# Casting two staged weight pieces from fp32 to bf16 with GpSimd-issued on-chip transfers instead of VectorE and ScalarE

**Trace summary.** How to read it: one execution, slowest core, us unless ns; L and a number is a source line. 1 busy time by engine, 2 the same in 40 slices (tenths; PEclk the granted TensorE clock), 3 DMA queues, 4 the chain that set the end, 5 groups by cost and what they waited for, 6 DMA issues and landing times.

```text
span 257.6 us, 4890 instructions; the slowest of 8 cores (257.1 to 257.6 us)
## 1 busy us (share of the span) xinstructions
PE 232.2 (90%) x1702; PEld 140.5 (55%) x1702; DVE 203.1 (79%) x433; ACT 171.2 (66%) x333; POOL 55.1 (21%) x69
## 2 busy tenths in 40 slices
PE   0139999999999999999999999999999989989893
PEld 0024434444364658787534497588885556545562
DVE  2489999966679999599778999795678887988812
ACT  1499998896497986257767798782016555554661
POOL 3415075022100053322202300335140400000000
PEclk9985988888888888888888888888899999999999
DMA  7999640222313020102000002129900697000000
GB/s 178 271 306 273 208 145 25 78 45 41 61 23 81 3 85 23 62 0 81 0 3 0 3 18 66 32 57 126 104 0 13 118 114 75 3 3 24 1 3 23
DMA packets 13973, 17.85 MB, mean 69 GB/s; under 512 B 2870, under 2 KB 11894, under 8 KB 13686
## 3 DMA queue, kind: packets, MB, share of 16 engines
q1 hardware_dynamic: 12796, 16.48, 28.3%
q0 software_dynamic: 1152, 1.05, 2.6%
HBM read 12.25 MB, written 0.29 MB: 49 GB/s over the span
## 4 chain that ended last, share of the span: by engine, by line
PE 77%; DVE 9%; ACT 8%; DMA 3%; issue 1%; SPq 0%
PE mm L1781 14%; PE mm L1803 13%; PE mm L1869 7%; PE mm L1815 7%; PE bank_y L2053 4%; PE bank_s L2128 4%; DMA arena_c<-in_w_gate_up 3%; DVE hacc L1389 3%; PE mm L1832 3%; PE bank_s L2034 3%; PE bank_y L2056 3%; PE mm L1883 3%; ACT xs_mem L481 2%; PE bank_t L1762 2%; PE bank_y L1988 2%; PE bank_y L1977 1%
## 5 line engine op out<-in xcount | busy, mean ns | idle before, releaser
L1781 PE MATMUL mm<-xnT,win 128*128 128x512 f32 x80 | 44.0, 701 | 0.0
L1803 PE MATMUL mm<-xparts,wguT 128*128 128x512 f16 x128 | 34.7, 436 | 0.0
L1781 PEld LDWEIGHTS mm<-xnT,win 128*128 128x128 f32 x80 | 17.1, 222 | 20.0 <-issue 19.9
L1803 PEld LDWEIGHTS mm<-xparts,wguT 128*128 128x128 bf16 x128 | 13.6, 108 | 19.5 <-issue 19.4
L910 ACT ACTIVATE arena_b<-arena_b,dtok 128x128 f32<-128x128 f32 x64 | 20.1, 399 | 0.0
L820 POOL TENSOR_TENSOR arena_d<-arena_d 128x256 f32<-128x256 f32 x7 | 8.1, 1162 | 55.2 <-ACT arena_d L1191 55.2
L1389 DVE CUSTOM_DVE_ANT_0 hacc<-mm,mask 128x512 bf16<-128x512 f32 x25 | 16.7, 682 | 2.4 <-PE mm L1883 2.4
L1614 DVE TENSOR_TENSOR h<-hsil,mm 128x512 f32<-128x512 f32 x16 | 10.9, 684 | 9.6 <-PE mm L1803 5.9
L1869 PE MATMUL mm<-wo,arena_b 128*128 128x256 f32 x64 | 18.3, 443 | 0.0
L1815 PE MATMUL mm<-wpT,arena_c 128*128 128x256 bf16 x128 | 17.5, 305 | 0.0
L2128 PE MATMUL bank_s<-xs_mem,arena_c 128*32 128x128 f32 (+3 forms) x384 | 15.8, 255 | 1.8 <-DVE zs_mem L1708 0.8
(11 more groups left out here) (269 smaller groups left out, 563.7 us busy)
## 6 DMA issues: line engine op xcount, KB each, us to landing
arena_b<-acum_d SPq DMA_DIRECT2D x8, 512.0 KB, 5.2
arena_c<-in_w_gate_up SPq DMA_DIRECT2D x2, 1024.0 KB, 11.1
arena_a<-arena_a SPq DMA_DIRECT2D x12, 128.0 KB, 5.8
arena_b<-arena_a SPq DMA_DIRECT2D x12, 128.0 KB, 7.1
win<-in_W_in SPq DMA_DIRECT2D x1, 1312.0 KB, 16.5
x<-in_u SPq DMA_DIRECT2D x2, 512.0 KB, 7.1
arena_a<-in_w_proj SPq DMA_DIRECT2D x1, 1024.0 KB, 19.3
arena_c<-h POOLq DMA_DIRECT2D x8, 128.0 KB, 2.3
```

The costliest lines, as they stand in the source:

```text
L1781: last = nc.tensor.matmul(bank_of(tile)[0:cols, :], g.win[:, k, c0:c0 + cols], g.xnT[:, k, :], start=(k == 0), stop=(k == KD - 1))
L1803: last = nc.tensor.matmul(bank_of(tile), g.wguT[:, k, col:col + P], part[:, k, :], start=(k == 0 and part is g.xhi), stop=(k == KD - 1 and ...
```

**Old kernel.**

| what | value |
|---|---|
| time, median of 2 runs | 259.98 us (259.72 to 260.25) |
| the profiled execution's own time | 259.42 us |
| its span, slowest core | 257.6 us (8 cores: 257.1 to 257.6) |
| TensorE matmul busy | 232.2 us (90%) |
| VectorE busy | 203.1 us (79%) |
| ScalarE busy | 171.2 us (66%) |
| GpSimd busy | 55.1 us (21%) |
| chain that ended last | TensorE 77%, VectorE 9%, ScalarE 8%, DMA 3%, issue 1% |

**Reference program.**

```python
# x: [2, 1024, 256]; two layers, each with an attention-like and a feed-forward branch
xn = _layernorm(x)
x = x + _L0_attn_ref(xn, ...) + _L0_ffn_ref(xn, w_gate_up, w_proj)
...
def ternary_quant(w_fp32, g=64):
    w = w_fp32.astype(jnp.bfloat16)                  # the cast that the change moves
    w_g = w.reshape(-1, g)
    scale = jnp.clip(jnp.mean(jnp.abs(w_g), axis=-1, keepdims=True), 1e-08, None)
    q = jnp.clip(jnp.round(w_g / scale), -1, 1)
    w_hat = (q * scale).reshape(w.shape)
    return w + jax.lax.stop_gradient(w_hat - w)

def _L0_ffn_ref(x, w_gate_up, w_proj):
    gate, up = jnp.split(x @ ternary_quant(w_gate_up).T, 2, axis=-1)
    hn = rms_norm(_silu(gate) * up)
    return hn @ ternary_quant(w_proj).T
```

**Modification.** The bf16 copies of pieces 1 and 2 are no longer made by a VectorE instruction and a ScalarE instruction. GpSimd waits for the load of piece 2 and then issues two transfers from SBUF to SBUF that cast on the way, between its work on the low part of the first span (`low_turned(0)`) and `value_bias`. A transfer adds 16 to its semaphore, so the wait in `straight_through` is for 16 there. Piece 0 stays with VectorE.

```diff
-    def to_bf16(act, p):
-
-        act.wait_ge(ld_gu[p], 16)
-        nc.scalar.copy(wb[p], stage[p]).then_inc(wb_ready[p], 1)
+    def to_bf16_sent(pool, p):
+
+        pool.wait_ge(ld_gu[p], 16)
+        nc.gpsimd.dma_start(wb[p], stage[p]).then_inc(wb_ready[p], 16)
...
@@ straight_through
-        engine.wait_ge(wb_ready[p], 1)
+        engine.wait_ge(wb_ready[p], 16 if p else 1)
...
@@ gpsimd
             low_turned(0)
+            pool.wait_ge(setup.ld_gu[2], 16)
+            for p in range(1, 3):
+                setup.to_bf16_sent(pool, p)
             setup.value_bias(pool)
...
@@ scalar
             take_conv(0, 5)
-            setup.to_bf16(act, 2)
             setup.small_loaded(act)
...
@@ vector
             setup.straight_through(dve, nc.vector, 0)
-            setup.to_bf16_early(dve, 1)
             setup.keep(dve, 1)
```

**Forecast.** TensorE was taken to bound the kernel from 36 us, ScalarE's evacuations and means to pace it before. Removed casts gain about 0 and added transfers cost about 0, slightly more to lose: 260.1 us, range 259.2 to 261.8.

**Effect.** The kernel now needs 0.98% more time.

The time went from 259.86 us (median of 13 runs, 259.57 to 260.27) to 262.62 us (median of 14 runs, 261.03 to 264.65). The ratio is 1.0098, with a 95% interval of 1.0066 to 1.0131: 1.0% slower, outside the range of 259.2 to 261.8 us. The ratio is taken from the fast runs alone, the medians from all of them, so the two differ a little.

What follows compares the result with a forecast made beforehand.

Steps and rivals of the forecast that it cites:

- The two removed casts gain about 0: Between 22 and 40 us: VectorE's 1.22 us and ScalarE's 2.00 us casts turn into waiting; path gain about 0.
- VectorE's 1.2 us: VectorE's removed cast at 22.23 us: ends as longer waiting for TensorE before its second gated product, 1.43 us already.
- piece 1's copy lands at 31 to 34 us: Transfers issued near 27 to 28 us, after piece 2's load, were estimated to take 4 to 7 us.
- VectorE waits 0 to 1 us: VectorE reads piece 1's copy near 33.6 us without its cast; wait 0 to 1 us against about 1.2 us gained.
- the scaling from the small transfers: Existing casting transfers, a quarter the size, land in 2.3 us; four times the data beside other loads gives 4 to 7.
- The decay loads may move by a microsecond: Decay loads queued behind piece 2's copy may move by a microsecond, against ScalarE's 3.2 us of room.
- ScalarE has 3.2 us of room for that delay: ScalarE, around its removed cast and tap sum: 3.2 us of room against decay loads moving by a microsecond.
- The rival for the slower side: VectorE stands about 10 us on piece 1's copy, some 4 us hide, kernel near 266 us; over 2% slower: 0.08.

**Why the prediction was wrong.**

The main cause: the two casting transfers occupy the 16 DMA engines for 5.2 us (20.8% of the 25 us between 20 and 45 us) and push back a store and loads that ScalarE waits for. SyncE stores a small table of running sums to DRAM and loads it back over all partitions as the decay rows, the input of ScalarE's decay exponents; behind these exponents ScalarE empties the PSUM bank of the first "z" tile, which TensorE needs for its first gate tile. On the slowest core ScalarE's first decay exponent started at 44.10 us instead of 39.25, it emptied the first "z" bank only at 52.6 us, and TensorE stood 3.2 us ahead of the first gate tile. With the two transfers added to the kernel before and both engine casts kept, it took 262.81 us beside 260.03; with both casts taken away and nothing sent, 259.73 us.

1. **The two removed casts gain about 0: right for the time.** With the casts gone and no transfer the time was 259.73 us beside 260.03. On the slowest core ScalarE's idle time ahead of its tap sum, for which it waits on TensorE, was 2.99 us instead of 1.19, as forecast. VectorE's 1.2 us were to end as a longer wait ahead of its second gated product, and that missed: the wait stayed at 1.43 us.

2. **Issued near 27 to 28 us and 4 to 7 us under way, piece 1's copy lands at 31 to 34 us (28 plus 7 would make 35), and VectorE waits 0 to 1 us: the landing came out by two errors that cancel.** On the slowest core the two transfers were issued at 26.0 and 26.8 us and landed 7.7 and 9.9 us later; over the eight cores piece 1 took 7.5 to 8.6 us and piece 2 9.2 to 10.3. So the scaling from the small transfers (2.3 us for a quarter of the data) gave too short a time, and the earlier issue made up for it. VectorE waited 0.24 us on the slowest core, and up to 1.4 us on another, which is beside the point.

3. **The decay loads may move by a microsecond: the step that failed.** No row stood behind that size. The loads were issued at a median of 38.64 us over the eight cores instead of 34.55, 4.1 us later. The prediction counted the DMA engines only as a delay of the new transfers and not the new transfers as a delay of everything behind them: the engines were already 0.84 busy from 22 to 30 us, so 5.2 us of added work had to come out at the other end. It came out in two places. On the slowest core most of it was in SyncE's queue: a small load took up to 2.21 us to issue instead of 0.43, and the store was started 2.95 us late; from the store to the loads it took another 1.55 us more. Over the eight cores the second part was the larger: the median store started 1.7 us later (on three cores it started earlier), and the median time from its start to the loads' grew by 3.6 us.

4. **ScalarE has 3.2 us of room for that delay: mis-sized too.** The 3.2 us were the 1.2 us of idle time and the 2.0 us of the removed cast. But the cast had run while the decay rows were still on their way: on the three cores where ScalarE was seen to wait for them before the change they came at 39.2 to 39.7 us, 0.2 to 0.9 us after the cast had ended. With the cast kept and both transfers added, ScalarE did it from 36.65 to 38.67 us and then idled for 6.36 us. Removing the cast gave no room for a late load. What room there was can be read off the cores, of the change and of the kernel with the transfers added: those whose exponents began by 41.7 us cost TensorE nothing, and those from 42.2 us on cost it 0.7 us and more; from 39.3 us that is about 2.4 us, at a granted clock of 0.87 to 0.88. A delay of 1.7 us in the issue of the loads (piece 1 alone sent, 260.20 us, ratio 1.0006) stayed inside, 4.1 us did not. On another chip, at 0.97 to 0.99, one early transfer cost 0.3 to 0.4% (244.20 and 244.00 us beside 243.16).

5. **The rival for the slower side named the wrong wait.** It had VectorE stand for a late copy. VectorE's wait stayed under 1.5 us where a copy some 10 us late was feared; the wait that counted was ScalarE's, for a transfer that the diff does not touch. That it is a matter of when the traffic runs is shown by the loads' issue: with piece 2 alone sent once the decay rows had landed they went out at a median of 33.29 us, with piece 1 alone sent early at 36.25. The times of these two, 259.95 and 260.20 us beside 260.03, do not show it by themselves, as a single early transfer stayed inside the room here; two transfers sent late were not run.

Why the median moved by more than a typical core did: the time is that of the slowest of eight cores, and the delay differs from core to core (first exponent at 41.17 to 45.00 us). The mean span rose by 1.8 us (257.3 to 259.1), the slowest one by 3.3 (257.6 to 260.9).

**What to carry to other kernels.**

An on-chip transfer is not free because the engine it relieves is busy: before moving work to the DMA engines, look at what is on them in that stretch and, above all, which small transfer behind it an engine waits for, also where the diff does not name it. Time freed on an engine is room for a later load only if the engine, and not that load, came last there; compare the landing of the load with the end of the removed instruction. Where the copy is needed late, issue it after the awaited transfers: here, with piece 2 sent once the decay loads were in, the kernel took 259.95 us beside 260.03, where a single early one cost 0.1 us on this chip and 0.3 to 0.4% on another.

**What the runs showed of the hardware.**

- In the stretch of 28 to 34 us on the slowest core, the casting transfers moved 261 packets in 78.7% of the engines' time, 0.29 us for each (0.787 x 6 us x 16 / 261). SyncE's queue beside it had 874 packets in 24.9%, 0.027 us for each, where it had moved 1,342 packets before. Between 30 and 32 us, where the casting transfers filled the engines (99.8%), the two queues moved 110 and 134 packets: nearly one for one, so the large ones took nearly all of the time. The Trainium skill, page "DMA: Bandwidth & Descriptors", section on queues, rings and completion order, says that each DMA engine goes round its queues packet by packet. The 110 and 134 agree with that; the 261 and 874 of the whole stretch would not, if both queues had had work all the time. No run here changed the size of the packets.
- The full engines showed at the issuing side too: SyncE's issue of a 1 KB or 128 KB load took 0.43 us before and up to 2.21 us on the slowest core while the casting transfers ran, up to 3.23 us on another core (core 4) of the same execution. The store that came next on this queue started at 32.43 us on the slowest core, although VectorE had its data ready at 28.44 us.
- A casting transfer of 128x2048 kept the 16 engines for 2.6 us (half of 5.2). It reads 1 MB of fp32 and writes 0.5 MB, so it moves its fp32 side at about 400 GB/s; issued once the loads were done, it landed in 4.4 us.
- The same kernel took 260.03 us on one chip and 243.16 us on another, at mean granted clocks of mostly 0.87 to 0.88 and of 0.97 to 0.99. On the first chip both occurred within one execution: with the two casts taken away, four cores at 0.99 to 1.00 had spans of 238.9 to 240.4 us and the other four, at 0.87 to 0.88, of 256.7 to 257.6 us.
